# Attention units of sequence 1 grouped, and every engine's queue laid anew, in a three-layer block on eight cores

### What does this kernel compute?

```python
# layer 1
qkv = rms(x) @ w_qkv.T;  w = exp(rms(k))
y = sigmoid(rms(q)) * (cumsum(w * v) / (cumsum(w) + 1e-6))
u, g = split(y @ w_swiglu.T);  x = ln(x + x + (u * silu(g)) @ w_out.T)
# layer 2
h = ln(x) * ln_w + ln_b
q, k, v, qx = [(fp8(clip(h / s_in)) * s_in) @ w * s_w]      # one s_in, s_w each
kx, vx = split(ctx @ w_kv_x.T)
q, k, qx, kx = ln per head
core, xout = softmax(q k.T / sqrt(128)) v, softmax(qx kx.T / sqrt(128)) vx
x = ln(x + fp8(clip(concat(core, xout) / smooth)) @ wproj.T * scales)
# layer 3
combine = top-2 of softmax(x @ Wr + br)
a = gelu(x @ W1 + b1 + 2 * (x @ A1[e]) @ B1[e]) * combine[e]
x = ln(x + sum_e(a) @ W2 + combine.sum() * b2 + 2 * sum_e (a @ A2[e]) @ B2[e])
```

### What does the change do?

No matmul is added or dropped. ORDER changes: units (2,1) and (3,1) follow (1,1) directly, and then come (5,0), (6,0), (7,0); before, they alternated with those. The order of the weight loads, the order of every engine's queue, the banks of the projections and the choice of engine for many small steps change with it. cat_scale of units 10, 11, 14 and 15 is on ScalarE; GpSimd takes 3 cat_add in place of 5 and 10 split_low in place of 8. In the front gate_up and mix_down alternate more closely, and the first kx projection follows gate_up 9. The filler (stay_busy) before the first y is 4 and 2 turns in place of 4, 4 and 2, with 4 turns ahead of the first qkv.

```diff
-ORDER = [(0, 0), (1, 0), (0, 1), (2, 0), (3, 0), (4, 0), (1, 1), (5, 0), (2, 1), (6, 0), (3, 1), (7, 0), (4, 1), (5, 1), (6, 1), (7, 1)]
+ORDER = [(0, 0), (1, 0), (0, 1), (2, 0), (3, 0), (4, 0), (1, 1), (2, 1), (3, 1), (5, 0), (6, 0), (7, 0), (4, 1), (5, 1), (6, 1), (7, 1)]
-CHUNKS = [("qkv", 0), ("qkv", 1), ("q", 1), ("k", 0), ("ug", 0), ("vx", 0), ("q", 0), ("ug", 1), ("kx", 0), ("out", 0), ("ug", 2), ("k",
-    1), ("ug", 3), ("out", 1), ("q", 2), ("v", 0), ("q", 3), ("v", 1), ("kx", 1), ("q", 5), ("vx", 1), ("q", 4), ("q", 6), ("proj", 1),
+CHUNKS = [("qkv", 0), ("qkv", 1), ("q", 0), ("ug", 0), ("k", 0), ("vx", 0), ("out", 0), ("ug", 1), ("ug", 2), ("ug", 3), ("q", 2), ("out",
+    1), ("q", 1), ("kx", 0), ("k", 1), ("v", 0), ("q", 3), ("v", 1), ("kx", 1), ("q", 5), ("vx", 1), ("proj", 2), ("proj", 0), ("q", 4),
...
-KEPT_V = {"dve": [("v", 0, 0), ("vx", 1, 1)], "act": [("vx", 0, 0), ("vx", 0, 1), ("vx", 1, 0), ("v", 1, 0), ("v", 0, 1), ("v", 1, 1)]}
-CAT_SUMS = {"dve": [2, 4, 5, 7, 8, 9, 10, 11, 13, 14, 15], "pool": [1, 0, 3, 6, 12]}
-FRONT_SUMS = {"dve": [(0, 0), (0, 1), (1, 0), (1, 1)], "pool": []}
+KEPT_V = {"dve": [("vx", 0, 1), ("v", 0, 0), ("vx", 1, 1), ("v", 1, 1), ("v", 0, 1)], "act": [("vx", 0, 0), ("vx", 1, 0), ("v", 1, 0)]}
+CAT_SUMS = {"dve": [0, 2, 3, 5, 6, 7, 8, 9, 10, 11, 13, 14, 15], "pool": [1, 4, 12]}
+FRONT_SUMS = {"dve": [(0, 0), (0, 1), (1, 0)], "pool": [(1, 1)]}
...
+                def cat_scale(act, n):
...
+                    for h in range(UNIT):
+                        done = act.activation(cy[:, n % 2, h * P:(h + 1) * P], p_pv[:, h, :], ACT.Identity,
+                                              scale=smooth_recip[:, at + h:at + h + 1])
+                    done.then_inc(cat_scaled, 1)
...
                 head_apply(act, ("kx", 1, 1))
...
-                keep_probs(act, 10)
-                exponent(act, 12)
-                keep_heads(act, ("kx", 1, 1))
                 keep_probs(act, 11)
+                cat_scale(act, 10)
                 keep_heads(act, ("q", 6, 1))
                 exponent(act, 13)
+                cat_scale(act, 11)
                 keep_probs(act, 12)
...
-                exponent(act, 15)
                 load_table(act, ACT.Gelu_apprx_tanh)
...
                 cat_steps(dve, 12)
+                reciprocal(dve, 14)
+                keep_resid(dve, 0)
+                row_max(dve, 15)
                 add_out(dve, 0)
                 ln_statistics(dve, 0)
-                reciprocal(dve, 14)
                 cat_scale(dve, 13)
                 ln_apply(dve, 0)
-                row_max(dve, 15)
                 cat_steps(dve, 13)
                 cat_round(dve, 12)
+                reciprocal(dve, 15)
                 cat_add(dve, 13)
                 logits_of(dve, 0)
-                cat_round(dve, 13)
                 choose(dve, 0, 0)
-                reciprocal(dve, 15)
+                cat_steps(dve, 14)
                 leave_out(dve, 0)
                 first_inputs(dve, 0)
-                cat_scale(dve, 14)
                 choose(dve, 0, 1)
```

More of the change, by code:

```diff
@@ L64 @@
[L64 to L70, removed]
@@ L488, in _ @@
                 sp.dma_start(ctx_in[:], a["ctx"]).then_inc(ctx_loaded, 16)
-                for n in range(1, 7):
+                for n in range(1, 6):
                     load_weights(sp, n)
                 sp.dma_start(vec[:], a["vec"]).then_inc(vec_loaded, 16)
-                for n in range(7, len(CHUNKS)):
+                for n in range(6, len(CHUNKS)):
                     load_weights(sp, n)
@@ L848, in _ @@
                 project_out(pe, 2)
-                project_out(pe, 3)
+                turn_heads(pe, ("q", 7, 0))
                 turn_probs(pe, 8)
@@ L852, in _ @@
                 score(pe, 10)
-                turn_heads(pe, ("q", 7, 0))
-                project(pe, ("q", 6, 1))
                 turn_heads(pe, ("q", 4, 1))
-                project_out(pe, 4)
+                project(pe, ("q", 7, 1))
+                project_out(pe, 3)
+                turn_probs(pe, 9)
                 weigh(pe, 8)
                 score(pe, 11)
-                turn_probs(pe, 9)
-                project(pe, ("q", 7, 1))
+                project(pe, ("q", 6, 1))
+                weigh(pe, 9)
@@ L861, in _ @@
+                turn_heads(pe, ("kx", 1, 1))
+                project_out(pe, 4)
+                turn_heads(pe, ("q", 5, 1))
+                score(pe, 12)
                 project_out(pe, 5)
-                turn_heads(pe, ("q", 5, 1))
-                weigh(pe, 9)
-                score(pe, 12)
+                turn_probs(pe, 10)
                 project_out(pe, 6)
-                turn_probs(pe, 10)
-                turn_heads(pe, ("kx", 1, 1))
+                weigh(pe, 10)
+                turn_probs(pe, 11)
@@ L881, in _ @@
+                score(pe, 15)
                 project_out(pe, 11)
-                turn_heads(pe, ("q", 7, 1))
                 weigh(pe, 13)
-                score(pe, 15)
+                turn_probs(pe, 14)
                 turn_xt(pe, 0)
-                turn_probs(pe, 14)
+                weigh(pe, 14)
                 route(pe, 0)
-                weigh(pe, 14)
+                project_out(pe, 12)
                 plain(pe, 0)
-                project_out(pe, 12)
+                turn_probs(pe, 15)
@@ L891, in _ @@
                 turn_mask(pe, 0, 0)
-                project_out(pe, 13)
-                base(pe, 0)
-                turn_probs(pe, 15)
-                plain(pe, 1)
-                base(pe, 1)
-                turn_mask(pe, 1, 0)
-                weigh(pe, 15)
+                weigh(pe, 15)
+                plain(pe, 1)
+                turn_mask(pe, 1, 0)
+                base(pe, 0)
+                base(pe, 1)
+                project_out(pe, 13)
                 change(pe, 0)
+                project_out(pe, 14)
@@ L900, in _ @@
+                plain(pe, 2)
                 change(pe, 1)
+                turn_weights(pe, 0)
+                base(pe, 2)
                 down(pe, 0)
-                plain(pe, 2)
-                turn_weights(pe, 0)
                 down(pe, 1)
-                base(pe, 2)
-                project_out(pe, 14)
+                plain(pe, 3)
                 change(pe, 2)
-                plain(pe, 3)
                 base(pe, 3)
+                project_out(pe, 15)
+                change(pe, 3)
@@ L910, in _ @@
                 plain(pe, 4)
+                expert_out(pe, 0)
+                expert_out(pe, 1)
                 down(pe, 2)
-                change(pe, 3)
                 base(pe, 4)
-                expert_out(pe, 0)
-                project_out(pe, 15)
-                expert_out(pe, 1)
                 plain(pe, 5)
+                base(pe, 5)
                 change(pe, 4)
+                turn_xt(pe, 1)
+                expert_out(pe, 2)
                 down(pe, 3)
-                base(pe, 5)
@@ L953, in _ @@
+                change(pe, 10)
                 base(pe, 11)
-                expert_out(pe, 7)
-                change(pe, 10)
                 down(pe, 9)
-                low_out(pe, 0)
                 expert_out(pe, 8)
-                change(pe, 11)
                 plain(pe, 12)
                 base(pe, 12)
+                change(pe, 11)
                 down(pe, 10)
+                turn_choice(pe, 1)
+                expert_out(pe, 9)
                 down(pe, 11)
                 plain(pe, 13)
+                change(pe, 12)
@@ L965, in _ @@
                 base(pe, 13)
-                change(pe, 12)
-                expert_out(pe, 9)
-                turn_choice(pe, 1)
+                expert_out(pe, 10)
+                plain(pe, 14)
+                change(pe, 13)
+                base(pe, 14)
                 down(pe, 12)
-                expert_out(pe, 10)
-                change(pe, 13)
-                plain(pe, 14)
-                base(pe, 14)
                 expert_out(pe, 11)
@@ L1151, in _ @@
+                scale_in(act, 0, 0)
+                gate(act, 10)
+                scale_in(act, 0, 1)
+                gate(act, 11)
                 split_high(act, ("v", 0))
-                gate(act, 9)
-                gate(act, 10)
-                scale_in(act, 0, 0)
-                gate(act, 11)
                 gate(act, 12)
+                head_apply(act, ("kx", 0, 0))
+                split_high(act, ("q", 3))
+                gate(act, 13)
                 split_high(act, ("v", 1))
-                gate(act, 13)
@@ L1159, in _ @@
-                scale_in(act, 0, 1)
-                split_high(act, ("q", 3))
                 gate(act, 14)
+                head_apply(act, ("q", 0, 0))
+                gate(act, 15)
                 keep_heads(act, ("kx", 0, 0))
-                gate(act, 15)
-                head_apply(act, ("q", 0, 0))
                 load_table(act, ACT.Exp)
+                head_apply(act, ("k", 0, 0))
                 head_apply(act, ("q", 1, 0))
```

(295 more changed lines are left out.)

455 lines of the change are left out of this document (211 added, 244 removed), and 15 rows, old and new, of tables (CHUNKS, PROJECTED, TURNS).

### What does the profiler show before the change?

How to read it: one execution, slowest core, us unless ns; L and a number is a source line. 1 busy time by engine, 2 the same in 40 slices (tenths; PEclk the granted TensorE clock), 3 DMA queues, 4 the chain that set the end, 5 groups by cost and what they waited for, 6 DMA issues and landing times.

```text
span 185.9 us, 3811 instructions; the slowest of 8 cores (183.2 to 185.9 us)
## 1 busy us (share of the span) xinstructions
PE 172.8 (93%) x1088; PEld 145.9 (78%) x1088; DVE 150.6 (81%) x446; ACT 131.1 (71%) x384; POOL 89.8 (48%) x128
## 2 busy tenths in 40 slices
PE   5697999999998999979999999999979999999990
PEld 5364889998765768858887998799868799999870
DVE  0028677979999899999999999999999888786373
ACT  4162947569999899999999989998548433343320
POOL 3222062104653689969889956572250533414311
PEclk9999998889999999999999999999999999999999
DMA  6899997220039999200000898000000000000000
GB/s 137 268 301 311 331 358 220 115 89 4 0 78 289 308 349 349 102 0 0 4 0 0 245 253 335 22 4 0 0 0 7 0 0 4 0 2 4 0 28 28
DMA packets 6355, 21.12 MB, mean 114 GB/s; under 512 B 704, under 2 KB 1088, under 8 KB 6336
## 3 DMA queue, kind: packets, MB, share of 16 engines
q1 hardware_dynamic: 6336, 20.89, 35.3%
HBM read 20.62 MB, written 0.26 MB: 112 GB/s over the span
## 4 chain that ended last, share of the span: by engine, by line
PE 58%; ACT 10%; DMA 9%; DVE 8%; issue 8%; POOL 3%; SPq 2%; POOLq 0%; DVEq 0%; ACTq 0%
PE region L546 9%; PE region L574 7%; DMA raw<-in_vx 6%; PE turn L355 6%; PE p_last L624 4%; PE region L558 4%; PE region L668 4%; PE cum L590 4%; ACT qn L1056 3%; PE cum L574 3%; ACT probs L1074 3%; PE p_last L574 3%; PE cum L606 3%; DMA raw<-in_kx 3%; PE region L682 2%
## 5 line engine op out<-in xcount | busy, mean ns | idle before, releaser
L1339 POOL TENSOR_TENSOR head_rstd<-head_rstd,half_neg 128x4 f32<-128x4 f32 x24 | 25.7, 1071 | 2.0
L1074 ACT ACTIVATE probs<-cum,negmax 128x128 f32<-128x128 f32 x64 | 24.1, 466 | 2.6 <-DVE negmax L1654 2.6
L1351 POOL TENSOR_TENSOR probs<-probs,precip 128x512 f32<-128x512 f32 x16 | 17.4, 1089 | 13.4 <-DVE precip L1659 13.4
L1056 ACT ACTIVATE qn<-region,head_shift,head_rstd 128x128 f32<-128x128 f32 x52 | 20.3, 546 | 0.6 <-DVE head_shift L1616 0.5
L1074 ACT ACTIVATION_READ_ACCUMULATOR probs<-cum,negmax 128x1 f32 x64 | 18.3, 305 | 0.0
L546 PEld LDWEIGHTS region<-yt,raw 128*128 128x128 f32 x128 | 17.3, 209 | 0.8 <-DMA raw<-in_ug 0.2
L546 PE MATMUL region<-yt,raw 128*128 128x128 f32 x128 | 17.6, 294 | 0.0
L1373 POOL TENSOR_TENSOR part<-act,weight 128x128 f32<-128x128 f32 x16 | 7.8, 494 | 18.4 <-ACT weight L1100 7.5
L1338 POOL TENSOR_SCALAR head_rstd<-head_stats 128x4 f32<-128x4 f32 x24 | 7.9, 329 | 15.7 <-DVE head_stats L1608 15.7
L355 PE MATMUL turn<-ident,qn 128*128 128x128 f32 x96 | 14.4, 274 | 0.0
L1112 ACT ACTIVATE act<-region,vec 128x128 f32<-128x128 f32 x16 | 5.9, 368 | 11.1 <-PE region L675 6.9
(11 more groups left out here) (230 smaller groups left out, 549.0 us busy)
## 6 DMA issues: line engine op xcount, KB each, us to landing
raw<-in_q SPq DMA_DIRECT2D x8, 512.0 KB, 8.6
raw<-in_proj SPq DMA_DIRECT2D x8, 512.0 KB, 11.2
raw<-in_ug SPq DMA_DIRECT2D x4, 512.0 KB, 15.4
raw<-in_w SPq DMA_DIRECT2D x4, 512.0 KB, 11.0
raw<-in_k SPq DMA_DIRECT2D x2, 512.0 KB, 13.6
raw<-in_vx SPq DMA_DIRECT2D x2, 512.0 KB, 9.8
raw<-in_kx SPq DMA_DIRECT2D x2, 512.0 KB, 9.7
raw<-in_out SPq DMA_DIRECT2D x2, 512.0 KB, 16.8
```

The source lines that it names most:

```text
L1056: done = act.activation(qn[:, NORM[item] % QN_RING, h, :], heads[:, h, :], ACT.Identity, bias=head_shift[:, n, h:h + 1], scale=head_rstd[: ...
L1074: done = act.activation(probs[:, n % 2, h, :], p_score[:, h, :], ACT.Exp, bias=negmax[:, n % 2, h:h + 1], accum_out=psums[:, n % 2, h:h + 1])
L1339: pool.tensor_tensor(rstd, rstd, half_neg[:, 0:UNIT], ALU.pow).then_inc(rooted, 1)
L1351: pool.tensor_tensor(probs[:, n % 2], probs[:, n % 2], precip[:, n % 2, :].unsqueeze(2).to_broadcast([P, UNIT, P]), ALU.mult).then_inc(p_n ...
```

### How long did it take before?

| | |
|---|---|
| time, median of 3 runs | 203.05 us (185.84 to 207.73) |
| profiled execution: its time | 187.61 us |
| its span on the slowest core | 185.9 us (all cores 183.2 to 185.9) |
| TensorE matmul busy | 172.8 us, 93% |
| VectorE busy | 150.6 us, 81% |
| ScalarE busy | 131.1 us, 71% |
| GpSimd busy | 89.8 us, 48% |
| chain that ended last, by engine | PE 58%, ACT 10%, DMA 9%, DVE 8%, issue 8%, POOL 3% |

### Faster or slower?

Run time went up by 2.3%.

The changed kernel is slower. In three rounds beside the kernel before it took 191.1 us in the median (from 188.7 us), the kernel before 186.06 us. The ratio of their times is 1.0231, with a 95% interval of 1.0172 to 1.0291: all of it on the slower side, but whether by more than 2% stays open. Some executions, two of the six of either kernel and the profiled one of the last experiment among them, had the TensorE clock lowered on cores of a die and took above 200 us; the ratios leave them out.

The account below looks back on a forecast made before the run. The prediction took TensorE, with short interruptions, to bound the kernel. From about 186.3 us, minus 0.5, plus 0.9, minus 1.3 gave 185.4 us, with a range of 181.8 to 189.6 us.

Parts of the forecast that it names:

- The premise that the middle is a matter of engines alone: From 70 to 90 us ScalarE is the busiest engine (9.81 and 10.00 of 10 us) and carries the chain of waits.
- front: At the start, u/g and out weights asked for earlier, kx no longer waited for amid the gating: about 0.5 us gained.
- ScalarE in the middle: Up to exponent 8, ScalarE's queue has one keep_heads and two keep_probs more, two v copies less: 0.9 us lost.
- VectorE at the end of sequence 0: From 131.5 to 143.8 us, one cat_scale leaves VectorE and the last row maximum precedes the layer norm: about 1.3 us gained.
- The way to the slower side: Sequence 1 projections and norms press on full ScalarE, with GpSimd's weight halves late: 190.5 us; slower by over 2%: chance 0.18.
- The dip of the clock: Between 30 and 40 us the granted clock of 0.81 withholds 1.9 us; this was expected to stay.

Follow-up runs that it names:

- the last experiment: The changed kernel with the load of proj 6 exchanged with b1, the load behind it, so asked for one load later: 193.26 and 193.81 us, ratio 1.0346.

### Why was the prediction wrong?

I forecast 185.4 us, the likeliest case within 2% of the kernel before, and 181.8 to 189.6 us as the range; it took 191.1 us in the median, at a ratio to the kernel before of 1.0231 (interval 1.0172 to 1.0291).

**The main cause.** A weight block, proj 6 of the output projection (counted from 0), lands after ScalarE's new queue asks for it, on five of eight cores by 1.0 to 3.7 us; ScalarE stands still, TensorE runs dry, on three of the five the clock falls for a while (0.83 granted over 110 to 120 us), and the slowest core sets the time. With this load put six places ahead in the weight queue, where half of w2 was, the ratio fell from 1.0231 to 1.0054, and with it put one load further back it rose to 1.0346. The slowest core, core 5, ended 8.9 us behind the fastest, core 1, which did not wait. Its row maxima of units 9 and 10, with the late block between them, lie 10.1 us apart, those of core 1 5.0 us: 5.1 of the 8.9 us arise there. Core 5 was 3.5 us behind at unit 9 already, 2.6 us of it at unit 1, after the loads asked for near 50 us.

**The premise that the middle is a matter of engines alone: this is the step that failed.** The sum had three terms, front, ScalarE in the middle and VectorE at the end of sequence 0, and none for the arrival of weights after 20 us. Before, no core waited for an output projection block, since 15.8 us lay between the request and the use; I took the absence of that wait for a property of the kernel. It was slack, and the change spent it. On core 5 the use came 10.4 us earlier (from 115.78 us to 105.43 us) and the request only 2.3 us earlier (from 100.02 to 97.76 us), which left 7.7 us for a load that took 11.35 us. In both kernels proj 6 stands behind the load that needs the buffer of kx 1, and that buffer comes free when kx 1 has been projected for sequence 1. But before it was the next load behind, and now it is the fourth. The two kernels' lists show it before any run: the changed one has proj 5 ahead of proj 6 in the loads, and proj 6 ahead of proj 5 among ScalarE's splits.

**The way to the slower side.** I named ScalarE pressed by the projections, with 190.5 us. The time was close, which was luck, for the mechanism was another: ScalarE was not overfull but idle for 3.7 us. Two units' head_apply (the norm's scale and shift) are 4.3 us, which on top of 185.4 us makes 189.7 us; for the rest up to 190.5 us I had no row. GpSimd's extra weight halves play a small part: the chain passes through two of them (2.49 us) before a buffer comes free for the load ahead of proj 6, but SyncE waited only 0.5 us for them, after 39.4 us for kx 1. What they cost was not measured by itself. With the late loads put right and all this work where the change has it, the ratio was 1.0011, so it cannot be the main cause.

**Front, forecast as 0.5 us gained.** The dip of the clock that I expected to stay is gone: over 30 to 40 us all eight cores had 1.00 after, where four had 0.81 and four 0.91 to 0.93 before. The last sum of layer 1 (the residual addition) came at 46.17 us in place of 46.95 us on core 1, and 1.5 us earlier in the median of the cores (46.45 in place of 47.97 us). So the front gained more than the 0.5 us. But the row maximum of unit 0 came at 55.16 us on core 1 after and at 54.49 us before: none of it is left there. TensorE's new order puts one more projection from the context, of 1.9 us, ahead of the first scores. Near 50 us new waits arose. Two projections from the context need kx 1 and vx 1 (the second blocks of these weights) at 53 and 56 us, while before vx 1 was first used at 62.39 us (core 0); five cores waited 0.6 to 2.4 us for vx 1. With only vx 1 exchanged with its neighbour in the weight queue, a q block, the ratio was 1.0268 (1.0185 to 1.035): the wait for vx 1 was gone, and on four cores ScalarE waited for a q block.

**ScalarE in the middle, forecast as 0.9 us lost.** I had priced what its new queue holds more or less of up to unit 8's exponent: copies of the turned heads (keep_heads), of the turned probabilities (keep_probs) and of v. On core 1, which had no late weights in this stretch, unit 8's row maximum came 46.9 us after unit 0's before and 44.5 us after it now; on the two other cores without late weights it is 45.6 us now, and before it was 46.8 to 47.7 us over the eight. The sign was wrong: 1.4 to 2.4 us gained, core by core. Part of that may be the projection that now stands ahead of unit 0, and the place numbered 8 holds another unit than before, so the figure is not the worth of the same work. The count of three kinds of steps is right from unit 0's exponent on; from the start of ScalarE's queue it would be three keep_heads and two keep_probs more and three copies of v less, 2.1 us at the same prices, still with the wrong sign.

**End of sequence 0, forecast as 1.3 us gained** by work taken off VectorE and by the last row maximum ahead of the layer norm. Sign and size came near. On core 1 the rest after the residual sum of sequence 0 is shorter by 1.7 us (47.9 in place of 49.6 us), and the first 0.7 us of it is there when TensorE turns the normed rows (2.5 us after the sum in place of 3.2 us). Row maximum 15, moved ahead, came at 131.8 us in place of 136.7 us. Against it, from unit 8's row maximum to that sum it takes 32.7 us where it took 32.2 us, and TensorE's wait for the layer norm grew from 1.0 to 1.3 us. Which of the moved steps gave the gain was not tested.

Of core 1's gain of 2.9 us (183.2 to 180.3 us) nothing reaches the metric: other cores lose more to the weights than that. With proj 6 asked for in the burst before, and vx 1 one load earlier, the new order of work was complete and the ratio 1.0011 (0.9974 to 1.0048). That is also short of the 0.9 us, a ratio of 0.995, that my three terms add up to; the cores then still lay 3.9 us apart, with waits for kx 1 and a q block left. A kernel whose kx 1 block finds a free buffer before 47 us was not tried, so that the rest of core 1's gain can be had is argued, not shown.

### What carries over to other kernels?

When queues are laid anew, list for each load when it can be issued (what frees its buffer, and what stands ahead of it in its queue) and when its first user comes. A load that no one waits for has slack, and the slack is a number to read in the profile; moving the user earlier spends it. The order of loads should follow the order of first use, and where one engine splits the weights in a fixed order, a late block holds up everything behind it: here a wait of 3.7 us put the next row maximum 5.1 us back.

With several cores look at all of them, not only at the slowest: here the fastest waited for none of the late weights (180.3 us against 183.2 us before), and the waits of the others showed what cost them time.

### What was not expected of the hardware?

The cores fall into pairs. In the four runs of the changed kernel behind the ratio the spans of cores (0, 1), (2, 3), (4, 5), (6, 7) were, for example, 187.0/180.3, 185.8/181.8, 181.6/189.2, 183.5/186.8 us in one and 181.2/189.6, 180.2/188.8, 180.5/185.1, 182.7/188.0 us in the next: in 15 of the 16 pairs the two lie 2.8 to 8.7 us apart, and which is the slow one changes from run to run. Cores 4 and 5 in the profiled execution, in stretches of 3 and 2 us (the last column is GB/s). Core 4:

```profile
49.00:52.00 3.00, 3.00 (x14) 1.72 (x13) 3.00 (x8) 3.00 (x9) 1.81 (x3) 1.00 1.03 380
...
96.00:98.00 2.00, 2.00 (x12) 1.68 (x12) 1.97 (x6) 2.00 (x7) 1.98 (x2) 1.00 0.94 320
98.00:100.00 2.00, 1.96 (x17) 1.75 (x16) 1.93 (x7) 2.00 (x11) 0.00 (x0) 1.00 0.96 348
```

Core 5:

```profile
49.00:52.00 3.00, 3.00 (x13) 1.63 (x12) 2.99 (x8) 3.00 (x9) 1.71 (x3) 1.00 0.68 205
...
96.00:98.00 2.00, 2.00 (x16) 1.77 (x15) 1.57 (x6) 2.00 (x9) 1.52 (x3) 1.00 0.17 5
98.00:100.00 2.00, 2.00 (x12) 1.68 (x11) 1.97 (x6) 2.00 (x6) 1.92 (x3) 1.00 0.64 169
...
108.00:110.00 2.00, 0.50 (x5) 0.30 (x3) 1.97 (x6) 0.87 (x2) 0.00 (x0) 1.00 1.01 408
```

Each core's times count from its own first instruction. That two cores of a pair start together is taken for granted here; the profile does not show it, and all of this reading rests on it.

Core 4 is a little ahead at 49 us and has its burst at 380 GB/s while core 5 gets 205. Core 5 waits 0.6 us for kx 1 and 0.7 us for vx 1 there and starts its next burst 2.2 us later than core 4 (95.61 against 93.41 us), when core 4's is under way. It reaches 408 GB/s only when core 4's has ended. The Trainium skill, HBM Reference, "Specifications (TRN2)", says that two cores of a pair share the bandwidth of one memory domain, and that a core that streams alone gets more than its share. The 408 GB/s agree with that, with the partner quiet (23 GB/s on core 4 in the same stretch). Other stretches fit it less well: core 4 has 320 GB/s beside 5 GB/s on core 5 at 96 to 98 us, and 380 GB/s beside 205 at 49 us. That sharing is why the same load took 7.5 us or less on one core and 11.35 us on another was not isolated by a run.
